# An image tower of edge filter, attention and a sign-weight layer on one core: a new order of slots, operand places and first transfers, and a mask added by TensorE instead of a minimum on VectorE

**Trace summary.** One profiled execution on the slowest core, in us unless ns is written; L12 is line 12 of the kernel. 1 busy time (PEld: TensorE's weight loads), 2 busy tenths in 40 slices (PEclk: granted clock), 3 DMA queues, 4 the chain that ended last, 5 costly groups with the idle time before them and its releaser, 6 DMA issues.

```text
span 453.2 us, 9824 instructions
## 1 busy us (share of the span) xinstructions
PE 370.3 (82%) x3588; PEld 260.4 (57%) x3588; DVE 299.1 (66%) x555; ACT 232.7 (51%) x385; POOL 165.8 (37%) x347
## 2 busy tenths in 40 slices
PE   0047666679899979999989999999899999999854
PEld 0024344456667656766666766667567676767632
DVE  1522263747878777878786868686877787888540
ACT  1023431625666647574655657565647475563521
POOL 8421431402535343535353435353424342332110
PEclk9985668969999999999999999999999999999996
DMA  3986387968495959586877768684664616450000
GB/s 122 242 187 167 104 215 196 235 172 215 124 237 154 235 141 245 134 237 167 227 164 217 186 201 202 193 197 143 174 189 106 184 61 188 122 156 26 26 23 23
DMA packets 72185, 74.05 MB, mean 163 GB/s; under 512 B 6378, under 2 KB 65994, under 8 KB 72138
## 3 DMA queue, kind: packets, MB, share of 16 engines
q1 hardware_dynamic: 72138, 73.42, 61.3%
HBM read 51.97 MB, written 21.04 MB: 161 GB/s over the span
## 4 chain that ended last, share of the span: by engine, by line
PE 42%; DMA 23%; SPq 8%; issue 8%; DVE 7%; ACT 7%; POOL 4%; ACTq 0%; POOLq 0%; DVEq 0%
DMA q_st<-top_rows 13%; PE bank L824 8%; PE bank L835 6%; SPq L312 6%; DMA qk_parts<-parts 6%; PE bank L947 4%; PE bank L911 4%; PE bank L884 3%; PE bank L850 3%; DVE rest L694 2%; POOL parts L447 2%; PE bank L950 2%; PE bank L928 2%; PE bank L913 2%; PE bank L886 2%
## 5 line engine op out<-in xcount | busy, mean ns | idle before, releaser
L701 DVE TENSOR_REDUCE top<-bank 128x4 f32<-128x1024 f32 x64 | 78.2, 1221 | 10.5 <-PE bank L886 10.2
L574 ACT ACTIVATE probs<-bank 128x1024 f32<-128x1024 f32 x64 | 65.4, 1021 | 30.3 <-PE bank L913 29.9
L911 PE MATMUL bank<-q_st,k_st 99*128 99x256 bf16 x256 | 46.5, 275 | 16.5 <-DMA q_st<-top_rows 16.1
L711 DVE TENSOR_TENSOR bank<-bank,cap_kq 128x512 f32<-128x512 f32 x64 | 44.5, 695 | 18.0 <-PE bank L928 17.8
L835 PE MATMUL bank<-rows,band 102*32 102x256 f32 x512 | 35.3, 421 | 25.6 <-DMA rows<-gray_padded 22.9
L694 DVE TENSOR_TENSOR rest<-bank,parts 128x512 f32<-128x512 f32 x32 | 20.6, 686 | 53.0 <-ACT parts L551 53.0
L884 PE MATMUL bank<-k_st,q_st 96*128 96x256 bf16 x256 | 47.0, 277 | 7.1 <-DMA k_st<-qk_parts 7.1
L947 PE MATMUL bank<-probs,v_ring 128*32 128x256 f32 x512 | 41.3, 394 | 6.7 <-DVE rest L694 5.2
L579 ACT ACTIVATE probs<-bank 128x512 f32<-128x512 f32 x64 | 38.0, 594 | 12.8 <-DVE bank L711 12.6
L471 POOL TENSOR_TENSOR attn<-u,recip 128x256 f32<-128x256 f32 x32 | 19.9, 621 | 66.4 <-DVE recip L722 66.2
L528 ACT ACTIVATE edge<-bank 128x512 f32<-128x512 f32 x32 | 19.1, 597 | 43.3 <-PE bank L835 43.3
(11 more groups left out here) (90 smaller groups left out, 761.4 us busy)
## 6 DMA issues: line engine op xcount, KB each, us to landing
x_sb<-in_x SPq DMA_DIRECT2D x16, 768.0 KB, 6.8
rows<-gray_padded SPq DMA_DIRECT2D x48, 256.0 KB
qk_parts<-parts SPq DMA_DIRECT2D x16, 768.0 KB, 4.3
q_st<-qk_parts SPq DMA_DIRECT2D x96, 128.0 KB, 2.8
k_st<-qk_parts SPq DMA_DIRECT2D x96, 128.0 KB, 2.9
gray_padded<-gray SPq DMA_DIRECT2D x16, 258.0 KB, 3.7
out_dram<-z SPq DMA_DIRECT2D x16, 256.0 KB, 2.7
rows<-gray_padded SPq DMA_DIRECT2D x32, 24.0 KB
```

What stands on the lines that cost most here:

```text
L574: nc.scalar.activation(probs[:, g, :, 0:S], ps_k0, ACT.Exp, scale=SCALE).then_inc(exp0_done, 1)
L701: nc.vector.tensor_reduce(top[:, 1, g // 2, :, g % 2], ps_hi, AX.X, ALU.max, negate=True).then_inc(max_hi_done, 1)
L711: nc.vector.tensor_tensor(ps_k1, ps_k1, cap_kq[:, :].unsqueeze(1).to_broadcast([P, G, P]), ALU.min).then_inc(capped, 1)
L911: nc.tensor.matmul(ps_k0[:, i, :], k[:, hh, 0:P], q[:, hh, :], start=(i == b * two), stop=False, skip_group_check=True)
```

**Old kernel.**

| stretch, us | TensorE busy | VectorE busy | ScalarE busy | GpSimd busy | TensorE clock granted | DMA share |
|---|---|---|---|---|---|---|
| 0 to 20 | 0.00 | 7.83 | 2.54 | 14.04 | 1.00 | 0.62 |
| 20 to 50 | 15.78 | 7.29 | 9.86 | 7.78 | 0.66 | 0.67 |
| 50 to 80 | 21.40 | 11.47 | 8.66 | 7.85 | 0.77 | 0.74 |
| 80 to 100 | 13.36 | 12.13 | 9.58 | 5.37 | 0.83 | 0.80 |
| 250 to 300 | 47.43 | 39.75 | 30.32 | 20.76 | 1.00 | 0.78 |
| 400 to 420 | 18.90 | 17.60 | 10.85 | 5.38 | 1.00 | 0.22 |
| 420 to 440 | 15.18 | 9.48 | 8.38 | 3.94 | 1.00 | 0.08 |
| 440 to 453.2 | 4.84 | 2.21 | 1.67 | 1.31 | 0.74 | 0.06 |
| whole span | 370.35 | 299.09 | 232.74 | 165.76 | | |

**Computes.**

```python
# x: (16, 3, 256, 256), 16 images; heads H = 16, d_k = 16, d_c = 64
gray = einsum('bchw,c->bhw', x, (0.2989, 0.587, 0.114))
h = abs(conv3x3(gray, scharr)).sum(axis=1) / 2            # (16, 256, 256)
n = layernorm(h)
c_q, c_kv = n @ W_dq, n @ W_dkv                            # 256 -> 64
Q, K, V = c_q @ W_uq, c_kv @ W_uk, c_kv @ W_uv             # 16 heads of 16
scores = where(causal, Q @ K.T / sqrt(16), -inf)           # 256 x 256 per head
h = h + (softmax(scores) @ V) @ W_o
h = h + layernorm(h) @ sign(weight).T
```

**Patch.** The minimum on VectorE (`cap`) goes away; `key_scores_second` adds the mask to all four heads of its block by one more product with the identity, and the exponential waits for TensorE directly. The operands get three places per kind instead of two, split by half, and a half is loaded only from complete parts; two thirds of the parts are stored before the last third. The maximum rows are sent from ScalarE's queue. The ones rows of `k_st` come by DMA from a small tile. SyncE's list starts with another order of first transfers, `h_ring` has 5 places instead of 8, the two first images' third part is made on VectorE, and within the slots each engine's list has a new order. The core of the diff:

```diff
-H_RING = 8
+H_RING = 5
+ST_RING = 3
+ON_VECTOR = 2
-        mask_kq = sb("mask_kq", [P, 2, P], BF16)
-        cap_kq = sb("cap_kq", [P, P])
+        mask_kq = sb("mask_kq", [P, G, P], BF16)
-        q_st = sb("q_st", [P, 2, H, S], BF16)
+        q_st = sb("q_st", [P, ST_RING, T, HALF, S], BF16)
...
@@ SyncE
             def store_parts(n):
-                need(sp, part2_done, n + 1)
-                sp.dma_start(... all six slots ...).then_inc(parts_out[n % 2], 16)
+                sp.wait_ge(part1_done, n + 1)
+                for slots in (slice(0, 2), slice(4, 6)):
+                    store_slots(n, slots, parts_out[n % 2])
+            def store_third(n):
+                sp.wait_ge(part2_done, n + 1)
+                store_slots(n, SLOTS_OF_PART[2], third_out[n % 2])
             def load_operands(n, hf):
-                need(sp, parts_out[n % 2], 16 * (n // 2 + 1))
-                if n >= 2:
-                    sp.wait_ge(k1_done, NG * (n - 2) + 2 * hf + 2)
+                sp.wait_ge(parts_out[n % 2], 2 * 16 * (n // 2 + 1))
+                sp.wait_ge(third_out[n % 2], 16 * (n // 2 + 1))
+                need(sp, k1_done, NG * (n - ST_RING + 1))
...
-            def load_max_rows(n, hf):
-                need(sp, mt_copied, 2 * n + hf + 1)
-                sp.dma_start(q_st[KQ:KM, ...], top_rows[:, :]).then_inc(row_in[hf], 16)
...
             for i in range(FIRST, LAST + 1):
-                load_rows(i + 3); load_projections at -3; load_outputs at -2
-                load_max_rows(i - 1, 1)
-                store_parts(i + 1); load_operands(i + 1, 0)
-                store_z(i - 3); load_max_rows(i, 0); store_gray(i + 4); load_x(i + 6)
-                load_operands(i + 1, 1)
+                i == -4: store_gray(0); load_rows(0); load_projections(); store_gray(1)
+                         load_x(2); load_rows(1); load_x(3); set_ones()
+                i == -3: store_gray(2); load_rows(2)
+                i == -2: store_parts(0); store_third(0); store_gray(3); load_rows(3)
+                         load_operands(0, 0); load_operands(0, 1)
+                i >= 0:  store_parts(i + 1); store_third(i + 1)
+                         load_x(i + 5)          # load_x(4) at 0
+                         load_operands(i + 1, 0); load_operands(i + 1, 1)
+                         load_outputs() at 0; store_gray(i + 4); load_x(5) at 0
+                         store_z(i - 3); load_rows(i + 4)
@@ ScalarE
             def copy_max_rows(n, hf):
                 nc.scalar.copy(top_rows[:, :], ps_mt[0:PARTS * HALF, 0:S]).then_inc(mt_copied, 1)
+                act.wait_ge(mt_copied, 2 * n + hf + 1)
+                act.dma_start(q_st[KQ:KM, n % ST_RING, hf, :, :], top_rows[:, :]).then_inc(row_in[hf], 16)
             def exp_second(n, g):
-                act.wait_ge(capped, at + 1)
+                act.wait_ge(k1_done, at + 1)
...
+                if live(i + 2):
+                    first_part(i + 2)          # was after normalize_y(i - 2)
                 if live(i + 3):
                     both_edges(i + 3)
@@ VectorE
-            def cap(n, g):
-                dve.wait_ge(k1_done, NG * n + g + 1)
-                nc.vector.tensor_tensor(ps_k1, ps_k1, cap_kq[:, :].unsqueeze(1).to_broadcast([P, G, P]),
-                                        ALU.min).then_inc(capped, 1)
+            # turn_values ahead of max_hi in each group; measure_y split off add_y, one step later
+            # third_part of images 0 and 1 here, of the others still on GpSimd
@@ TensorE
             def key_scores_second(n, g):
                 for i in range(G):
-                    last = nc.tensor.matmul(ps_k1[:, i, :], k[:, hh, P:S], q[:, hh, P:S],
-                                            start=True, stop=True)
-                last.then_inc(k1_done, 1)
+                    nc.tensor.matmul(ps_k1[:, i, :], k[:, hh, P:S], q[:, hh, P:S],
+                                     start=(i == 0), stop=False, skip_group_check=True)
+                nc.tensor.matmul(ps_k1[:, :, :], ident_bf[:, :], mask_kq[:, :, :], start=False, stop=True,
+                                 skip_group_check=True).then_inc(k1_done, 1)
...
+            # group 0: values(i-2, 3) ahead of hi_scores; then turn_y, turn_max(i-1, 1), expand_v
+            #          (were expand_v, turn_max, turn_y)
+            # groups 1 to 3: values ahead of hi_scores (were behind lo_scores)
+            # group 1: turn_x ahead of feed_forward; group 2: compress, turn_max(i, 0), project
+            #          (were project, turn_max, compress)
+            # group 3: expand_qk ahead of filters (was behind)
```

More of the change, by code:

```diff
@@ L104, in build @@
         taps = sb("taps", [P, FILTERS, TAPS])
+        taps_row = sb("taps_row", [FOOT, FILTERS, TAPS, TAPS])
         diag = sb("diag", [P, TAPS, RB])
         zeros = sb("zeros", [IMAGES, W2])
+        first = sb("first", [P, 1])
         raw_qk = sb("raw_qk", [P, D])
@@ L177, in build @@
         taps_in = sem("taps_in")
+        taps_ready = sem("taps_ready")
+        ones_drawn = sem("ones_drawn")
+        ones_in = sem("ones_in")
         ffn_in = sem("ffn_in")
@@ L181, in build @@
         cleared = sem("cleared")
+        out_in = sem("out_in")
         zeroed = sem("zeroed")
         edges_out = sem("edges_out")
+        warmed = sem("warmed")
         drawn = sem("drawn")
@@ L199, in build @@
         parts_out = [sem(f"parts_out{i}") for i in range(2)]
-        st_in = [[sem(f"st_in{s}{h}") for h in range(2)] for s in range(2)]
+        third_out = [sem(f"third_out{i}") for i in range(2)]
+        st_in = [[sem(f"st_in{s}{h}") for h in range(T)] for s in range(ST_RING)]
         row_in = [sem(f"row_in{h}") for h in range(2)]
@@ L296, in load_rows, with store_slots @@
                                  ).then_inc(rows_in[n % 2], 16)
+            def store_slots(n, slots, done):
+                sp.dma_start(parts_dram[n:n + 1, slots].rearrange("a c t p s -> p (a c t) s"),
+                             parts[:, n % 2, slots, :, :].rearrange("p c t s -> p (c t) s")).then_inc(done, 16)
             def store_parts(n):
-                need(sp, part2_done, n + 1)
-                sp.dma_start(parts_dram[n:n + 1].rearrange("a c t p s -> p (a c t) s"),
-                             parts[:, n % 2, :, :, :].rearrange("p c t s -> p (c t) s")
-                             ).then_inc(parts_out[n % 2], 16)
+                sp.wait_ge(part1_done, n + 1)
+                for slots in (slice(0, 2), slice(4, 6)):
+                    store_slots(n, slots, parts_out[n % 2])
@@ L317, in load_max_rows @@
-            def load_max_rows(n, hf):
-                need(sp, mt_copied, 2 * n + hf + 1)
-                sp.dma_start(q_st[KQ:KM, n % 2, hf * HALF:(hf + 1) * HALF, :],
-                             top_rows[:, :]).then_inc(row_in[hf], 16)
+                sp.wait_ge(parts_out[n % 2], 2 * 16 * (n // 2 + 1))
+                sp.wait_ge(third_out[n % 2], 16 * (n // 2 + 1))
+                need(sp, k1_done, NG * (n - ST_RING + 1))
+                for j in range(len(FROM_Q)):
+                    for st, (first, stride) in ((q_st, FROM_Q[j]), (k_st, FROM_K[j])):
+                        sp.dma_start(st[j * 2 * DK:(j + 1) * 2 * DK, n % ST_RING, hf, :, :],
+                                     bass.AP(parts_dram.tensor, (n * SLOTS + first) * slot + hf * P * S,
+                                             [[HALF * S, DK], [stride * slot, 2], [1, HALF * S]])
+                                     ).then_inc(st_in[n % ST_RING][hf], 16)
@@ L327, in load_taps @@
             def load_taps():
[L328 to L332, removed]
+                sp.dma_start(taps_row[:, :, :, :].rearrange("p f y x -> p (f y x)"),
+                             bass.AP(scharr.tensor, scharr.offset, [[0, FOOT], [1, FILTERS * TAPS * TAPS]])
+                             ).then_inc(taps_in, 16)
                 for r in range(RI - RB):
@@ L353, in load_outputs, with set_ones @@
                 sp.dma_start(raw_w[:, :, :], w_ffn.rearrange("(t p) i -> p t i", p=P)).then_inc(ffn_in, 16)
-                sp.dma_start(w_out[:, :, :], w_o.rearrange("(t p) n -> p t n", p=P)).then_inc(weights_in, 16)
+                sp.dma_start(w_out[:, :, :], w_o.rearrange("(t p) n -> p t n", p=P)).then_inc(out_in, 16)
+            def set_ones():
+                sp.wait_ge(ones_drawn, 1)
+                for s in range(ST_RING):
+                    sp.dma_start(k_st[KQ:KM, s, :, :, :].rearrange("p t h s -> p (t h s)"),
+                                 ones[:, :]).then_inc(ones_in, 16)
@@ L356, in _ @@
             load_x(0)
             load_taps()
-            clear_borders()
+            sp.wait_ge(zeroed, 1)
+            for row in (0, S + 1):
+                sp.dma_start(gray_dram[:, row, :], zeros[:, :]).then_inc(edges_out, 16)
             load_x(1)
             for i in range(FIRST, LAST + 1):
-                if live(i + 3):
-                    load_rows(i + 3)
+                if i == -4:
```

(137 more changed lines are left out.)

100 lines of the change are left out of this document (36 added, 64 removed).

**Forecast.** TensorE was taken to set the middle's pace, and waits through SyncE's one queue the start's. From 456 us, 20 less in the start and 4 in the middle gave 432 us, 8 times in 10 between 414 and 449.

**Effect.** The edit saved 3.0% of the run time.

The changed kernel takes 443.92 us (median of 11 runs), the kernel before 457.31 us (median of 10): a ratio of 0.970, 95% interval 0.966 to 0.975. It is faster, by 13 us; the prediction had 24. The profiled execution took 443.45 us, with a span of 441.6 us against 453.2.

The account below looks back on a forecast made before the run.

Parts of the forecast that it names:

- the stretch that the prediction wanted to shorten: Start: from the store of image 1's parts (66.88) to the first maximum rows' arrival (93.26), 26 us down to about 8.
- 20 us less in the start: Start: the shortened stretch of waits through SyncE's queue plus a few us won before it, about 20 us less in all.
- 4 in the middle: Middle: the net of added TensorE work and removed waits, 0.3 us per image less, 4 us over 14 images.
- the drain stays: End of the run: claimed unchanged, with no us gained or lost in the sum.
- a few us won before it: Start, ahead of the store of image 1's parts: a few us less, counted within the 20 us.
- The queue: Start: maximum rows stand behind stores and operand loads on SyncE, needing none; ScalarE issue helps cut 26 us to about 8.
- 0.9 for the product: Middle, TensorE: 512 columns more per group at 0.22 us, 14 us over 64 groups, about 0.9 us added per image.
- 1.3 us of waits: Middle, TensorE: waits for maximum rows (9.6 us in 10.8 images) and parts' remainder (4.7), 1.3 us per image, most removed.
- VectorE's minimum was not the bound: Middle: the mask's minimum, 44.5 us in all, leaves VectorE, which is not what limits there.
- The rival: Transfers hold the start (only 5 us won), middle waits return as others, 14 us on TensorE stay: 465 us; no separate chance given.

**Why the prediction was right in direction and range, and its sum wrong.**

Three parts are told apart by the filters that TensorE runs once per image: the start up to the filters of image 4, counted from 0, the middle from there to those of image 15, the last, and the end behind them.

The main cause of the outcome is that the change took TensorE's idle time (1.58 us an image) out of the middle, which fell by 10.9 us, and made the start 12.6 us shorter, 11.05 of them ahead of the stretch that the prediction wanted to shorten. Of these 23.5 us, 11.9 were lost in the end, 10.0 of them to one step of VectorE's list: the measure of `y` (its mean and variance), which now stands behind the next large maximum. With that step alone put back the changed kernel took 434.54 us in place of 443.92 (0.956 of the kernel before in place of 0.970).

The sum had 20 us less in the start, 4 in the middle and nothing in the end. That start and middle together came to 23.5, close to its 24, is luck: the start was 7.4 short and the middle brought 6.9 more.

**The end.** The prediction said that the drain stays. This step failed. In a slot's last group the changed VectorE does the sum `y`, then a turn of values, the large maximum, and only then the mean and variance; the measure starts at 399.82 us, 3.1 us after the sum ends at 396.71. In the kernel before it started 0.04 us after it (VectorE's timeline there):

```profile
397.87 0.69 DVE L733 TENSOR_TENSOR y<-bank,h_ring 128x512 f32<-128x512 f32 x1 [0.61 <-PE bank L824]
398.60 0.75 DVE L737 BATCH_NORM_STATS2 stats<-y 128x6 f32<-128x256 f32 x2
```

In the middle TensorE waits for nothing that hangs on this measure. In the end the other work of the slots is missing, and the chain goes measure, GpSimd's scale, ScalarE's normalisation, TensorE's turn of `yn`. In the changed kernel that turn waits 2.55 us, and the turn of the maxima behind it on TensorE's list, which needs an exponential that stands behind the normalisation on ScalarE, 0.78 us more (timeline of TensorE: start us, us, what, idle before it and what ended that):

```profile
403.54 0.66 PE L868 MATMUL bank<-ident,yn 128*128 128x128 f32 x4 [2.55 <-ACT yn L615]
404.97 0.37 PE L1017 MATMUL bank<-ident_bf,top_parts 128*24 128x128 bf16 x2 [0.78 <-issue]
405.28 0.61 PE L963 MATMUL bank<-q_st,k_st 99*128 99x256 bf16 x2
```

The last of these rows shows a second cost: the same pair of products took 0.38 us at 398.93. In the windows view (us; busy us and instructions of TensorE's products, its weight loads, VectorE, ScalarE and GpSimd; granted clock; DMA share; GB/s) the granted clock of the changed kernel falls to half, the lower of its two levels, after these waits around 403 us and after a like pair around 382 us (1.16 and 0.78 us):

```profile
380.00:384.20 4.20, 2.25 (x18) 1.27 (x18) 2.85 (x6) 2.82 (x5) 2.59 (x9) 1.00 0.02 6
384.20:387.70 3.50, 3.50 (x28) 1.83 (x27) 0.00 (x0) 1.94 (x4) 0.00 (x0) 0.52 0.01 4
387.70:400.00 12.30, 12.30 (x120) 9.26 (x116) 8.15 (x13) 3.38 (x5) 1.46 (x5) 1.00 0.07 24
400.00:405.00 5.00, 1.67 (x22) 0.89 (x22) 2.31 (x8) 2.61 (x5) 2.69 (x9) 0.98 0.00 0
405.00:408.00 3.00, 3.00 (x21) 1.68 (x25) 0.00 (x0) 1.93 (x4) 0.00 (x0) 0.50 0.03 10
```

With the measure put back behind the sum, the clock between 380 and 410 us is 1.00 and the end takes 95.9 us, 10.0 less. TensorE's waits for `yn` and for the turn of the maxima in it fall from 7.9 us (1.16, 2.55, 2.65 and twice 0.78) to 1.7; the two stretches at half clock, 6.5 us together, cost about 3 more (an estimate: the same work at the full clock takes half as long). Of the 11.9 us, 1.9 are left. The product of the mask can account for most of that: with the minimum put back on VectorE instead, the end was 1.7 us shorter. (The filters themselves stand 1.1 us later in the changed slot; counted without that, the end lost about 13 us, and about 1 us of it stays without a cause.)

**The start.** The prediction took the stretch of 26 us from the store of image 1's parts to the arrival of maximum rows of image 0, and let it shrink to about 8, since the rows only stood behind other transfers in SyncE's queue; with a few us won before it, 20 us in all. (It called these the first maximum rows. They are those of the second half of the heads; TensorE used the first half's at 80.57 us.) The start gained 12.6. The step that failed was to take the stretch for waiting. The windows view of the kernel before says otherwise:

```profile
66.88:93.30 26.42, 15.73 (x138) 10.18 (x137) 14.06 (x22) 10.38 (x18) 7.92 (x18) 0.89 0.86 223
```

TensorE has 15.73 us of its own work in it, so it could not come down to 8 as long as that work stayed in it. After the change the same two points stand at 55.83 and 81.89 us, still 26.06 us apart, now with 22.17 us of work (more of the scores falls behind the earlier store) and a DMA share of 0.93:

```profile
55.83:81.89 26.06, 22.17 (x169) 14.54 (x166) 19.48 (x27) 12.04 (x22) 7.99 (x19) 0.80 0.93 239
```

The gain came in the term that the sum had at "a few us": the store of image 1's parts goes out 11.05 us earlier (55.83 against 66.88). Of these, 5.1 us came before any attention work: the first filters start at 17.74 us in place of 22.89, with image 0's gray store landing in 2.57 us in place of 6.04. The other 5.9 us were not taken apart. The queue of the maximum rows is not their cause, nor is the expansion to queries and keys ahead of the filters: with the rows back on SyncE the store went out at 57.40 us, with the expansion back behind the filters at 55.76, and with the measure or the minimum put back, which hardly touch the start, at 56.75 and 57.16. What the third operand place, the divided store and the third part on VectorE add was not tried alone.

The queue was a smaller cause. Sending the maximum rows from ScalarE's queue, and nothing else, in the kernel before brought the filters of image 4 forward by 5.4 us, 3.3 of them behind the store of image 1's parts, where these rows begin to matter; sending them from SyncE's queue again in the changed kernel cost 5.3 us there (95.88 against 90.54 in the timelines), 3.8 of them behind the store. The Trainium skill, in "DMA: Bandwidth & Descriptors", section "Issuing engines are not separate DMA queues", says that transfers issued from several engines run on the same 16 DMA engines and that issuing from several saves only the time to initiate them. Here the trace shows more: in the kernel before the rows also stood behind SyncE's own waits, for the landing of the parts' stores above all (17.3 us between 40 and 100 us).

**The middle.** The prediction had 0.3 us less per image: 0.9 for the product, against 1.3 us of waits of which most would go. It came out at 23.27 - 22.28 = 0.99 us less over the same eleven images, or 0.84 against the 22.43 us of the steady order. The mechanism was right; both terms were mis-sized, and the forecast was too small for it. The product costs 0.76 us an image, measured by putting the minimum back (21.67 us an image), 0.19 us each, where the prediction took 0.22 from the four products of 512 columns in all. And all of the idle time went, not most of it: TensorE stood idle for 1.58 us an image in the kernel before (17.4 of 256.02 us), and the whole change without the mask's product gave 23.27 - 21.67 = 1.60 us an image. The Trainium skill, "TensorE: Matmul & The Clock Gate", section "Wait — 56ns, not 53.3ns?", gives 215.7 ns from start to start at 512 columns and the full clock. The trace agrees: a mask product of 512 columns of the changed kernel stands 0.22 us ahead of the next product (340.39 and 340.61 us).

The idle time did not go with the queue: with the rows back on SyncE the middle kept its 22.43 us. The order of the slot's end is needed for it. With the expansion to queries and keys back behind the filters it took 24.85 us and the whole 479.01 us: ahead of the filters, the expansion covers VectorE's maximum in the banks that the filters need (0.92 us of wait without it) and gets the remainder of the parts (what the first bf16 part of queries and keys leaves, cut by VectorE) ready before the values, which now stand ahead of the scores (1.36 us). These two make 2.28 of the 2.42 us. Sending the maximum rows from ScalarE without this order, in the kernel before, gave only 0.2 us an image (23.27 to 23.08), while the wait for the remainder rose from 3.8 to 6.3 us between 150 and 340 us. The values ahead of the scores and the third place of the operands were not tried alone, so which of them took out the wait for the rows is open.

**The mask itself.** The prediction was right that VectorE's minimum was not the bound and that the product is a cost; the sum had it as a loss of 0.9 us an image. In the new order the product costs more than it brings: with the minimum back and all else kept the time was 436.13 us in place of 443.92 and the profiled span 9.2 us shorter. The ratios to the kernel before, 0.960 (0.953 to 0.967) and 0.970 (0.966 to 0.975), just touch with their intervals; the 0.76 us an image is the firmer figure.

**The rival.** The prediction's way to no gain was that the transfers hold the start and that the waits of the middle come back as others. Of the first a part came: the stretch behind the store of image 1's parts stayed at 26 us, but the start gained 12.6 us in all, most of it ahead of that store. The second did not come: TensorE is busy 50.00 of 50 us. What was lost was lost in the one part that the sum had taken as unchanged.

**What to carry to other kernels.**

A stretch on the chain of waits is not all waiting: look up the bounding engine's busy time in it before you let it shrink. In a software pipeline, go through the run's end by itself: a step moved later in a list can cost nothing while others fill the time, and its delay, here with a clock drop behind it, once they are gone. When an engine has no idle time left, work that is moved onto it costs about its full length (here 0.19 us for a product of 0.22), however idle the engine was before.

**What the runs showed of the hardware.**

The granted clock fell without TensorE standing still for long: in the 4.20 us before the fall to 0.52 at 384 us it was busy 2.25 us and its longest wait was 1.16 us, and in the 5.00 us before that to 0.50 at 405 us it was busy 1.67 us and its longest wait was 2.55 us (windows view and timeline above). At the lower clock a pair of 256-column products took 0.61 us in place of 0.38. The prediction had no term for this, and in the profiled execution of the kernel before the clock stood at 1.00 from 100 to 440 us.
